# Ranks from comparisons with later tiles only, half of them taken from column sums on TensorE, with one eviction moved to ScalarE and the stages in a new order

## The chip, the cores and the metric

The kernel runs on one core of one Trainium2 chip. The metric is the device time of one execution in microseconds (us). Engines are called PE (TensorE), DVE (VectorE), ACT (ScalarE), POOL (GpSimd) and SP (SyncE, which here only issues DMAs).

## What is computed

Sixteen batches of 1024 rows with 256 features go through one layer of a graph attention network with two attention stages:

```
out = relu(x @ w1 + b1)                                   # 256 -> 512
h   = out @ Wf;  f1 = h @ a1;  f2 = h @ a2                # per batch, N = 1024
e   = leaky_relu(f1[:, None] + f2[None, :], 0.2)          # no mask
out = elu(elu(softmax(e) @ h)) + out
out2 = relu(out @ w2 + b2)                                # 512 -> 256
g   = out2 @ Wh;  second attention over g, masked by adj  # 1024 x 1024 mask
y   = layernorm(x + relu(elu(elu(softmax(e2) @ g)) + out2))
```

The first attention has no mask, and its logit depends on the sum f1[i] + f2[j] alone. The kernel therefore never makes its 1024 x 1024 matrix. It sorts the rows of h by f2, scales them by two exponentials, takes prefix sums from one end and suffix sums from the other, and picks for each row i the pair of sums at the place where f1[i] + f2[j] changes its sign.

## The kernel before

**One batch.** NT = 8 tiles of P = 128 rows, NQ = 4 quarters of 256 rows. `mlp1(b, q, h)` makes a half of the first layer for a quarter in PSUM bank h; `o1_evac` brings it to `o1f`, ACT for bank 0 and DVE for bank 1; `o1_high` (ACT) and `o1_low` (DVE) split it into a coarse and a fine part. `proj1(b, t, a)` multiplies tile t by half a of Wf with the two attention columns, twelve matmuls for each half; `h1_evac` brings half 0 by ACT (L952) and half 1 by DVE (L578) to `rows`, the one buffer for the 1024 rows of h (R = 516 columns).

**Ranks.** `columns` copies f1 and f2 of all tiles to `fc`; `f2_spread` (L324) has PE put f2 as one row on all partitions, `f2_copy` (L959) brings it to `f2row`. `rank(b, t)` on DVE compares the 128 values f2 of tile t, one on each partition, with the whole row: elements from the tile's own start on with "greater" (L605, 1024 to 128 elements wide), elements before it with "greater or equal" (L608, 128 to 896 wide), and equal ones of its own tile through a triangle `tri` (L613). Each writes 0/1 to `junk` and its count to `rk`. `places` adds the three counts to the index `idx1` (L622).

**Sort and sums.** `scatter` (POOL, L1206) writes the rows to DRAM in order of rank, eight indirect DMAs; `load_sorted` (SP, L188) reads them back to `rows`. For step s, `u_high` (ACT, L987), `u_low` (DVE, L636) and `v_parts` (DVE, L648, L651) make the scaled parts in `xb`; `sums_u`, `rest_u`, `sums_v`, `rest_v` (PE, L332 and L334) add them to two running sums in PSUM with triangular masks; `u_evac` and `v_evac` (ACT, L996, L1004) copy the state after each step to `stag`, two buffers for each of u and v, and `store_u`, `store_v` (SP, L197, L207) write it to the table `sums` in DRAM. `rest_u(s)` must wait for `u_evac(s)`. The next batch's `h1_evac` may not write `rows` before the last `u_low` and `v_parts`. `gather` (POOL, L1216) then reads for each row its sums, the DMA `got<-sums,idx`.

**Rest.** `gather_sum`, `exp1`, `elu1`, `g_transpose`, `g_sum`, `g_high`, `g_low` and `mlp2` make the second layer; `proj2` (PE, L401) and `h2_evac` (ACT, L1043) its projection; `g2_spread`, `g2_copy`, and per tile `logits` (DVE), `attend` (ACT), `p_transpose` (PE, L425), `p_copy` (ACT L1065 for half 0, DVE L719 for half 1), `agg` (PE, transposes L435 and product L437), `heads`, `exp2`, `elu2`, `norm_in`, `rstd`, `norm_out` the second attention and the norm. `load_res` and `store_out` (SP) bring the residual and take the result, two buffers `vb`.

**The order** is written out by hand, engine by engine, in a `body(i)` that holds work of up to four batches at once; each engine and the SP queue run strictly in that order, and semaphores hold them where data is not ready. There is no scheduler. Ahead of the loops SP issues all weight loads and the eight loads of `adj`, 512 KB each, and only then the first `load_x`. DVE splits all weights before its loop and makes the mask `noD` after its first body.

Of the kernel before, what the change touches and what calls it, by code (L numbers as in the profile page):

```python
# [17 lines left out]
P = 128  # L18
# [17 lines left out]
def gnn_layer_kernel(nc, xT, x, adj, adjT, w1, b1, w2, b2, wf, af, wh, ah, keep_dram, out):  # L36
# [19 lines left out]
    with ExitStack() as ctx:  # L56
        def sb(name, shape, dt):
# [14 lines left out]
        tri = sb("tri", [P, P], F32)  # L72
# [24 lines left out]
        junk = sb("junk", [P, N], U8)  # L97
# [34 lines left out]
        gfb = share[:, 4 * R:4 * R + N].rearrange("p (k n) -> p k n", k=KH)  # L132

        wfs = rows[:, 0:4, :].rearrange("p a n -> p (a n)")[:, 0:KH * H].rearrange("p (k n) -> p k n", k=KH)
        w2s = rows[:, 4:6, :].rearrange("p a n -> p (a n)")[:, 0:KH * O].rearrange("p (k n) -> p k n", k=KH)
# [3 lines left out]
                                         *(o1f[:, 1, m, :] for m in range(KH)))]  # L139
        junkw = junk[:, :].bitcast(BF16)  # L140
# [14 lines left out]
        ld_w0 ld_w1 ld_w2 ld_w3 ld_b ld_a ld_adj zrow st_zero made wa_done wh_done wl_done noD_done consts  # L155
# [4 lines left out]
        f2_row ranked rank_sum idx1_done signed idx2_done  # L160
# [3 lines left out]
        pe_m1a pe_m1b pe_h1a pe_h1b pe_f2 pe_u pe_uc pe_v pe_vc pe_q pe_m2 pe_h2 pe_g2 pe_pt0 pe_pt1 pe_ag  # L164
# [8 lines left out]
        def _(sp):  # L173
# [47 lines left out]
            def body(i):  # L221
                store_u(i + 1, 4)
                store_v(i + 1, 4)
                store_u(i + 1, 5)
                store_v(i + 1, 5)
                store_u(i + 1, 6)
                store_u(i + 1, 7)
                store_v(i + 1, 6)
                store_v(i + 1, 7)
                load_x(i + 3, 0)  # L230
                load_x(i + 3, 1)
                store_out(i, 0)
                load_res(i, 2)
                load_x(i + 3, 2)
                store_out(i, 1)
                load_res(i, 3)
                load_sorted(i + 2, 0)
                load_sorted(i + 2, 7)
                load_sorted(i + 2, 1)
                load_sorted(i + 2, 6)  # L240
                load_sorted(i + 2, 2)
                load_sorted(i + 2, 5)
                load_sorted(i + 2, 3)
                load_x(i + 3, 3)
                load_sorted(i + 2, 4)
# [4 lines left out]
                store_v(i + 2, 0)  # L250
                store_v(i + 2, 1)
                store_v(i + 2, 2)
# [19 lines left out]
            for i in range(-3, B):  # L272
                body(i)
# [1028 lines left out]
```

## Time and profile before

| | |
|---|---|
| time, median of 3 runs | 2239.21 us (2235.78 to 2248.29) |
| the profiled execution's own time | 2244.61 us |
| its span | 2242.9 us, 37044 instructions |
| busy share of PE, PE weight load, DVE, ACT, POOL | 85%, 78%, 80%, 61%, 18% |
| mean granted PE clock | 0.948 of full speed |

An engine's busy time is the union of its instructions. Those of PE are pipelined, so that successive matmuls overlap in the records and a fully packed PE shows 100%. Behind a row, in brackets, stands how long its engine was idle before it and which instruction ended that. The span is about 16 repetitions of one pattern of some 129 us with a lead-in and a tail; the clearest mark of a repetition is the DMA of the first gather of a batch.

### The profile page before, as it was taken

To read this page: it belongs to the slowest core of one execution; us is meant where nothing else is said; L and a number is where in the kernel's file an instruction comes from. 1 tells how busy PE (TensorE), PEld (TensorE's weight loads), DVE (VectorE), ACT (ScalarE), POOL (GpSimd) and SP (SyncE) were. 2 spreads that over 40 slices of the span, in tenths; PEclk is the share of its full clock that TensorE was granted. 3 is DMA by queue.
4 is the path that set the end of the run, shared out by engine and by line. 5 is a ranking of instruction groups with operands and counts; after the bars stand their busy time and mean duration, and the time that the engine had idled before them with its cause. 6 is when DMAs were issued, how large, how long until landed. Compare 5 with 4: busy or idle time off the path is not lost.

```text
span 2242.9 us, 37044 instructions
## 1 busy us (share of the span) xinstructions
PE 1913.8 (85%) x12160; PEld 1745.0 (78%) x12160; DVE 1791.7 (80%) x3905; ACT 1376.4 (61%) x2529; POOL 402.3 (18%) x426
## 2 busy tenths in 40 slices
PE   4586989989898999989899898989989898977765
PEld 3575888879787888978788897878879797876644
DVE  4456897979888788979889797888979798897754
ACT  1354766767576666757676666667666676666532
POOL 0111112122221212222220212222021222212100
PEclk9888999999999999999999999999999999989987
DMA  4252416143251614334160524425062433416100
GB/s 150 71 185 79 163 38 213 58 167 118 100 171 48 205 52 171 109 123 161 53 208 29 189 91 138 146 69 192 29 211 69 161 124 100 156 37 219 35 28 23
DMA packets 123329, 262.98 MB, mean 117 GB/s; under 512 B 13826, under 2 KB 30978, under 8 KB 123140
## 3 DMA queue, kind: packets, MB, share of 16 engines
q1 hardware_dynamic: 94468, 159.17, 20.8%
q0 software_dynamic: 28672, 101.47, 13.7%
q8 instruction: 98, 1.61, 0.3%
q14 instruction: 91, 0.75, 0.1%
HBM read 142.35 MB, written 118.23 MB: 116 GB/s over the span
## 4 chain that ended last, share of the span: by engine, by line
PE 46%; DVE 20%; DMA 13%; issue 11%; SPq 3%; POOL 3%; ACT 3%; POOLq 0%; DVEq 0%; ACTq 0%
PE pair L437 10%; PE pair L282 6%; PE pair L284 6%; PE pair L283 6%; DVE junk L605 5%; PE pair L300 5%; DMA sums<-share 4%; DVE junk L608 3%; DMA got<-sums,idx 3%; PE pair L425 3%; POOL sorted_rows L1206 3%; DMA out<-vb 3%; PE pair L373 3%; PE pair L332 2%; DVE xm L708 2%
## 5 line engine op out<-in xcount | busy, mean ns | idle before, releaser
L437 PE MATMUL pair<-h,pt 128*128 128x256 f32 x2048 | 518.5, 411 | 0.0
L437 PEld LDWEIGHTS pair<-h,pt 128*128 128x128 f32 x2048 | 418.6, 210 | 64.3
L282 PE MATMUL pair<-wfh,o1h 128*128 128x258 f32 x1024 | 312.7, 305 | 9.0 <-ACT rows L952 5.8
L300 PE MATMUL pair<-xf,w1f 128*128 128x256 f32 x1024 | 250.1, 392 | 63.4 <-DMA xf<-in_xT 25.1
L283 PE MATMUL pair<-wfl,o1h 128*128 128x258 f32 x1024 | 290.0, 283 | 0.0
L284 PE MATMUL pair<-wfh,o1l 128*128 128x258 f32 x1024 | 289.7, 283 | 0.0
L300 PEld LDWEIGHTS pair<-xf,w1f 128*128 128x128 f32 x1024 | 192.0, 196 | 90.8 <-issue 67.6
L1216 POOL DMA_INDIRECT got<-sums,idx x128 | 143.3, 1120 | 648.9 <-DMA sums<-share 430.0
L425 PE MATMUL pair<-ident,xm 128*128 128x128 f32 x1024 | 160.2, 280 | 62.6 <-ACT xm L1058 55.5
L282 PEld LDWEIGHTS pair<-wfh,o1h 128*128 128x128 f32 x1024 | 194.9, 190 | 12.3 <-issue 10.5
L1206 POOL DMA_INDIRECT sorted_rows<-rows,idx x128 | 144.6, 1130 | 314.7 <-DVE idx L622 279.9
L283 PEld LDWEIGHTS pair<-wfl,o1h 128*128 128x128 f32 x1024 | 195.4, 191 | 1.8
L284 PEld LDWEIGHTS pair<-wfh,o1l 128*128 128x128 f32 x1024 | 194.9, 190 | 0.0
L1058 ACT ACTIVATE xm<-xm,mn 128x1024 f32<-128x1024 f32 x128 | 146.3, 1143 | 67.7 <-DVE mn L711 67.5
L425 PEld LDWEIGHTS pair<-ident,xm 128*128 128x128 f32 x1024 | 123.8, 144 | 79.7 <-issue 63.9
L708 DVE SCALAR_TENSOR_TENSOR xm<-g2row,g1s 128x1024 f32<-128x1024 f32 x128 | 163.5, 1277 | 3.3 <-ACT g2row L1051 3.3
L711 DVE CUSTOM_DVE_ANT_0 xm<-xm,noD 128x1024 f32<-128x1024 f32 x128 | 156.8, 1225 | 4.4
L282 PE MATMUL pair<-xb,w2h 128*128 128x256 f32 x512 | 152.5, 298 | 3.8 <-DVE xb L554 3.8
L727 DVE TENSOR_SCALAR qb<-pair,rz 128x256 f32<-128x256 f32 x128 | 61.9, 484 | 117.4 <-PE pair L437 114.9
L987 ACT ACTIVATE xb<-rows 128x516 fp32r<-128x516 f32 x128 | 92.7, 725 | 96.8 <-DMA rows<-sorted_rows 95.1
L976 ACT ACTIVATE signs<-share,fc 128x1024 int8<-128x1024 f32 x128 | 146.4, 1144 | 6.6
L636 DVE SCALAR_TENSOR_TENSOR xb<-rows,xb 128x516 fp32r<-128x516 f32 x128 | 95.9, 750 | 62.2 <-ACT xb L987 61.5
(125 smaller groups left out, 4722.1 us busy)
## 6 DMA issues: line engine op xcount, KB each, us to landing
sums<-share SPq DMA_DIRECT2D x256, 258.0 KB, 2.7
rows<-sorted_rows SPq DMA_DIRECT2D x128, 258.0 KB, 4.1
xf<-in_xT SPq DMA_DIRECT2D x64, 256.0 KB, 3.9
vb<-in_x SPq DMA_DIRECT2D x64, 256.0 KB, 2.8
out<-vb SPq DMA_DIRECT2D x64, 256.0 KB, 2.7
o1f<-in_adj SPq DMA_DIRECT2D x4, 512.0 KB, 12.0
sorted_rows<-rows,idx POOLq DMA_INDIRECT x128, 3.1
got<-sums,idx POOLq DMA_INDIRECT x128, 5.1
```

The costliest lines, as they stand in the source:

```text
L282: nc.tensor.matmul(dst, ah_, bh_, start=start, stop=False)
L283: nc.tensor.matmul(dst, ah_, bl_, start=False, stop=False)
L284: return nc.tensor.matmul(dst, al_, bh_, start=False, stop=stop)
L300: mm = nc.tensor.matmul(bank[h][:, (m % 2) * Q:(m % 2 + 1) * Q], w1f[:, k, c], xf[:, q % 2, k, :], start=k == 0, stop=k == KF - 1)
L425: mm = nc.tensor.transpose(bank[6][:, c * P:(c + 1) * P], xm[:, t % 2, n * P:(n + 1) * P], ident[:, :])
L437: mm = nc.tensor.matmul(bank[7][:, 0:O], pt[:, t % 2, c * P:(c + 1) * P], h2[:, c, 0:O], start=c == 0, stop=c == NT - 1)
L708: dve.scalar_tensor_tensor(y, g2row[:, 0, :], g1s[:, t:t + 1], g2row[:, 1, :], ALU.add, ALU.min)\
L711: dve.tensor_tensor_reduce(y, y, noD[:, t, :], GROW, 3e38, ALU.add, ALU.min, mn[:, t:t + 1])\
L976: act.activation(signs[:, :], f2row, ACT.Sign, bias=fc[:, 0, t:t + 1], accum_out=sg[:, t:t + 1])\
L1058: act.activation(a, a, ACT.Exp, bias=mn[:, c], scale=-1.0, accum_out=zs[:, c]).then_inc(S["p_exp"], 1)
L1206: pool.indirect_dma_start(rows_d, bass.IndirectOffsetOnAxis(ap=idx1[:, t:t + 1], axis=0), rows[:, t, :], None).then_inc(S[f"st_row{t}"], 16)
L1216: pool.indirect_dma_start(got[:, t % 4, :], None, tab, bass.IndirectOffsetOnAxis(ap=idx2[:, t:t + 1], axis=0))\
```

## The change

Four things are done together.

1. **Half of the comparisons go.** Tile t is compared with the elements behind it only, 896 to 128 of them, and with its own tile under a strict triangular mask. The number of elements before the tile that rank ahead of it follows from the same 0/1 blocks, read by columns: `above` keeps the blocks in bf16, and the new `below(b, t)` has PE multiply each of the 8 - t blocks, as the stationary operand, by a column of ones, 36 matmuls of one column for a batch, into eight columns of bank 2. `places` takes base + counts - column sums; `base` is a constant.
2. **`h1_evac` of half 1** moves from DVE to ACT as `h1_evac_b`.
3. **New order** of the bodies on all five queues. The body is cut at another point and counted one batch further (a `body(i)` from -4 where there was -3), so the same depth of batches is under way.
4. **Lead-in.** The loads of `w2`, `wh`, `ah` and `adj` and their preparation come after the first body; `adj` lands in `got` in place of a half of `o1f`.

```diff
-                w.wait_ge(S["ranked"], 3 * NT * b + 3 * t)
-                dve.tensor_scalar(junk[:, d:N], f2row[:, d:N], f2, 0.0, ALU.is_gt, ALU.add,
-                                  accum_out=rk[:, 0, t:t + 1]).then_inc(S["ranked"], 1)
-                if t > 0:
-                    dve.tensor_scalar(junk[:, 0:d], f2row[:, 0:d], f2, 0.0, ALU.is_ge, ALU.add,
-                                      accum_out=rk[:, 1, t:t + 1]).then_inc(S["ranked"], 1)
+                w.wait_ge(S["pe_below"], NT * b + t - 1)
+                dve.scalar_tensor_tensor(above[:, c:c + P], f2row[:, d:d + P], f2, f(m_lt[:, :]),
+                                         ALU.is_gt, ALU.mult, accum_out=rk[:, 0, t:t + 1]).then_inc(S["above_ready"], 1)
+                if t < NT - 1:
+                    dve.tensor_scalar(above[:, c + P:c + N - d], f2row[:, d + P:N], f2, 0.0, ALU.is_gt, ALU.add,
+                                      accum_out=rk[:, 1, t:t + 1]).then_inc(S["above_ready"], 1)
...
-                w.wait_ge(S["ranked"], 3 * NT * b + 3 * t + 2)
-                dve.scalar_tensor_tensor(junk[:, d:d + P], f2row[:, d:d + P], f2, tri[:, :],
-                                         ALU.is_equal, ALU.mult, accum_out=rk[:, 2, t:t + 1]).then_inc(S["ranked"], 1)
...
+            def below(b, t):
...
+                w.wait_ge(S["above_ready"], 2 * NT * b + 2 * t + 2)
+                if t == 0:
+                    w.wait_ge(S["g_f"], NT * b)
+                for u in range(t, NT):
+                    c = (t % 2) * N + (u - t) * P
+                    mm = nc.tensor.matmul(bank[2][:, u:u + 1], above[:, c:c + P], ones1[:, :], start=t == 0 and u == 0,
+                                          stop=True, skip_group_check=True)
+                mm.then_inc(S["pe_below"], 1)
...
+                dve.tensor_tensor(rks[:, :], rks[:, :], base[:, :], ALU.add).then_inc(S["rank_sum"], 1)
                 w.wait_ge(S["rank_sum"], b + 1)
-                dve.tensor_tensor(idx1[:, :], rks[:, :], rk[:, 2, :], ALU.add).then_inc(S["idx1_done"], 1)
+                w.wait_ge(S["pe_below"], NT * b + NT)
+                dve.tensor_tensor(idx1[:, :], rks[:, :], bank[2][:, 0:NT], ALU.subtract).then_inc(S["idx1_done"], 1)
...
-                dve.tensor_copy(rows[:, t, C:R], bank[1][:, 0:C]).then_inc(S["h1_1"], 1)
+                act.activation(rows[:, t, C:R], bank[1][:, 0:C], ACT.Copy).then_inc(S["h1_1"], 1)
```

**Three places of the new order.** On PE, where f2 is spread, before (L324 the spread, L300 `mlp1`, L435 and L437 `agg`, L425 `p_transpose`):

```order
L324 MATMUL pair<-ident,fc 128x128 [waits fc_copied,h1_1]
L324 MATMUL pair<-ident,fc 128x128 x7
L300 MATMUL pair<-xf,w1f 128x256 [waits f2_row,ld_x0]
L300 MATMUL pair<-xf,w1f 128x256 x3
L300 MATMUL pair<-xf,w1f 128x256 [waits f2_row,ld_x0]
L300 MATMUL pair<-xf,w1f 128x256 x3
L435 MATMUL pair<-ident,o2f 128x128 [waits p_1,p_0,w2_done]
L435 MATMUL pair<-ident,o2f 128x128
L437 MATMUL pair<-h,pt 128x256 x8
```

and now (L329 the spread, L447 `p_transpose`, L457 and L459 `agg`, L342 `below`, L303 `mlp1`):

```order
L329 MATMUL pair<-ident,fc 128x128 [waits fc_copied,h1_1]
L329 MATMUL pair<-ident,fc 128x128 x7
L447 MATMUL pair<-ident,xm 128x128 [waits p_exp,p_1,g2_row]
L447 MATMUL pair<-ident,xm 128x128 x3
L457 MATMUL pair<-ident,o2f 128x128 [waits p_1,p_0,w2_done]
L457 MATMUL pair<-ident,o2f 128x128
L459 MATMUL pair<-h,pt 128x256 x8
L342 MATMUL pair<-ones,above 128x1 [waits g_f,above_ready]
L342 MATMUL pair<-ones,above 128x1 x7
L342 MATMUL pair<-ones,above 128x1 [waits above_ready]
L342 MATMUL pair<-ones,above 128x1 x6
L303 MATMUL pair<-xf,w1f 128x256 [waits f2_row,ld_x0]
```

An `agg` and a `p_transpose` now stand between the spread and the first work that needs its copy.

On DVE, the `p_copy` that this `agg` needs, before (L719, behind the ranks of three tiles):

```order
L605 TENSOR_SCALAR junk,rk<-share,fc 128x768 [waits ranked,f2_row]
L608 TENSOR_SCALAR junk,rk<-share,fc 128x256
L613 SCALAR_TENSOR_TENSOR junk,rk<-share,fc,tri 128x128 [waits ranked]
L719 COPY pt<-pair 128x512 [waits pe_pt1,pe_ag]
L605 TENSOR_SCALAR junk,rk<-share,fc 128x640 [waits ranked,f2_row]
```

and now (L742, well ahead of the first rank; between them stand L731 and L734, the logits of the last tile):

```order
L742 COPY pt<-pair 128x512 [waits pe_pt1,pe_ag]
L758 SCALAR_TENSOR_TENSOR qb<-eb,qb 128x256 [waits e2]
L760 TENSOR_TENSOR qb<-qb,pair 128x256 [waits q2]
L583 TENSOR_TENSOR xb<-share,xb 128x1024 [waits g_hi]
L606 COPY fc<-rows 128x16 [waits h1_1,h1_0]
L608 TENSOR_REDUCE fmx<-fc 128x1 [waits fc_copied]
L731 SCALAR_TENSOR_TENSOR xm<-g2row,g1s 128x1024 [waits g2_row,pe_pt1]
L734 ISA xm,mn<-xm,noD 128x1024 [waits l_relu]
```

Both that `p_copy` and the last logits now stand ahead of the ranks.

On PE, the projections `proj2`, which stood one by one between the sums (L401, before), stand ahead of them but for the last (L423, now), and a half `proj1` and two transposes are put between the sums instead. Now:

```order
L423 MATMUL pair<-whf,o2f 128x258 [waits h2_done,o2_f]
L423 MATMUL pair<-whf,o2f 128x258
L350 MATMUL pair<-xb,m_ge 128x258 [waits o2_f,v_lo]
L352 MATMUL pair<-xb,m_ge 128x258
L350 MATMUL pair<-xb,m_ge 128x258
L352 MATMUL pair<-xb,m_ge 128x258
L423 MATMUL pair<-whf,o2f 128x258 [waits h2_done,o2_f]
L423 MATMUL pair<-whf,o2f 128x258
L350 MATMUL pair<-xb,m_le 128x258 [waits idx1_done,u_lo]
```

On SP, `store_out` and `load_res` stood among the first stores of the sums; now a pair of them stands among the last:

```diff
-                store_out(i, 2)
-                load_res(i + 1, 0)
-                store_u(i + 2, 0)
-                store_u(i + 2, 1)
...
+                store_v(i + 2, 7)
+                store_out(i, 2)
+                store_u(i + 2, 6)
+                load_res(i + 1, 0)
+                store_u(i + 2, 7)
```

## Rows read from the trace of the kernel before

**Rows 1.** The profile's page, busy time, share and instructions of each engine
```profile
PE 1913.8 (85%) x12160; PEld 1745.0 (78%) x12160; DVE 1791.7 (80%) x3905; ACT 1376.4 (61%) x2529; POOL 402.3 (18%) x426
```

**Rows 2.** Chain that ended last: first gather of batches 0, 1, 15 (start, us, what)
```profile
141.63 5.36 DMA got<-sums,idx
...
253.24 4.42 DMA got<-sums,idx
...
2060.29 4.21 DMA got<-sums,idx
```

**Rows 3.** PE in order of time, one repetition (start, us, what, idle before, releaser)
```profile
1605.60 1.04 PE L324 MATMUL pair<-ident,fc 128*128 128x128 f32 x8
1607.90 3.69 PE L300 MATMUL pair<-xf,w1f 128*128 128x256 f32 x16 [1.26 <-ACT share L959]
1614.70 0.66 PE L435 MATMUL pair<-ident,o2f 128*128 128x128 f32 x2 [3.11 <-DVE pt L719]
1615.16 6.31 PE L437 MATMUL pair<-h,pt 128*128 128x256 f32 x16
...
1628.91 0.63 PE L425 MATMUL pair<-ident,xm 128*128 128x128 f32 x4 [2.00 <-ACT xm L1058]
...
1629.59 3.62 PE L437 MATMUL pair<-h,pt 128*128 128x256 f32 x16
...
1733.78 1.04 PE L324 MATMUL pair<-ident,fc 128*128 128x128 f32 x8
...
1757.08 1.04 PE L425 MATMUL pair<-ident,xm 128*128 128x128 f32 x4 [3.20 <-ACT xm L1058]
```

**Rows 4.** Busy time of each engine in stretches, with the granted clock of PE
```profile
core 0: us, PE busy (x) PEld busy (x) DVE busy (x) ACT busy (x) POOL busy (x), PEclk, DMA share, GB/s
1615.00:1623.00 8.00, 8.00 (x33) 6.75 (x32) 7.37 (x27) 3.62 (x10) 0.00 (x0) 0.65 0.01 2
...
1641.57:1671.05 29.48, 24.99 (x172) 22.70 (x171) 22.51 (x40) 22.77 (x43) 1.43 (x2) 1.00 0.63 218
1671.05:1727.00 55.95, 55.28 (x392) 52.24 (x391) 51.81 (x101) 39.69 (x73) 11.90 (x10) 1.00 0.35 110
```

**Rows 5.** DVE in order of time: first rank and the index
```profile
1607.79 1.28 DVE L605 TENSOR_SCALAR_CACHE_REDUCE junk<-share,fc 128x1024 uint8<-128x1024 f32 x1 [0.52 <-ACT share L959]
...
1624.27 0.17 DVE L622 TENSOR_TENSOR idx<-rks,rk 128x8 uint32<-128x8 f32 x1
```

**Rows 6.** DVE time of L608 alone over one repetition
```profile
1599.00:1727.60 128.60, 5.24 (x14) 0.97 0.37 124
```

**Rows 7.** Groups by form (count, busy us, mean ns of one, idle before)
```profile
L605 DVE TENSOR_SCALAR_CACHE_REDUCE junk<-share,fc 128x1024 uint8<-128x1024 f32 x16 | 20.5, 1279 | 10.5 <-ACT share L959 10.5
L578 DVE COPY rows<-pair 128x258 f32<-128x258 f32 x128 | 53.6, 419 | 17.6 <-PE pair L284 17.6
L952 ACT ACTIVATE rows<-pair 128x258 f32<-128x258 f32 x128 | 48.2, 377 | 78.0 <-PE pair L284 71.9 <-DVE noD L921 6.1
L324 PE MATMUL pair<-ident,fc 128*128 128x128 f32 x128 | 16.6, 273 | 0.5 <-DVE rows L578 0.5
L324 PEld LDWEIGHTS pair<-ident,fc 128*128 128x128 f32 x128 | 14.3, 137 | 0.7 <-DVE rows L578 0.7
```

**Rows 8.** The start of the sums: ACT, the SP queue, ACT in order of time
```profile
1641.57 0.72 ACT L987 ACTIVATE xb<-rows 128x516 fp32r<-128x516 f32 x1 [6.26 <-DMA rows<-sorted_rows]
...
1644.12 0.42 SPq L219 DMA_DIRECT2D out<-vb  x1
1649.38 0.33 SPq L213 DMA_DIRECT2D vb<-in_x  x1
...
1653.22 0.60 ACT L996 ACTIVATE share<-pair 128x516 f32<-128x516 f32 x1 [2.21 <-DMA sums<-share]
```

**Rows 9.** The lead-in, PE, DVE and SP in order of time
```profile
25.11 9.82 PE L300 MATMUL pair<-xf,w1f 128*128 128x256 f32 x32 [25.11 <-DMA xf<-in_xT]
...
40.59 2.49 DVE L921 TENSOR_SCALAR noD<-o1f 128x1024 uint8<-128x1024 int32 x4
...
110.28 0.76 DVE L636 SCALAR_TENSOR_TENSOR xb<-rows,xb 128x516 fp32r<-128x516 f32 x1 [11.31 <-ACT xb L987]
...
132.51 0.32 SPq L197 DMA_DIRECT2D sums<-share  x1
```

More of the change, by code:

```diff
@@ L379, in mlp2 @@
                     return
+                if b == 0 and q == 0:
+                    w.wait_ge(S["wl_done"], 5)
                 w.wait_ge(S["g_lo"], NQ * b + q + 1)
@@ new lines, in body @@
+                rest_v(i + 2, 6)
+                sums_v(i + 2, 7)
+                rest_u(i + 2, 6)
+                sums_u(i + 2, 7)
+                agg(i + 1, 0)
+                p_transpose(i + 1, 1, 0)
+                proj1(i + 3, 1, 0)
+                p_transpose(i + 1, 1, 1)
+                proj1(i + 3, 1, 1)
+                mlp1(i + 3, 2, 0)
+                agg(i + 1, 1)
+                p_transpose(i + 1, 2, 0)
+                mlp1(i + 3, 2, 1)
+                proj1(i + 3, 2, 0)
@@ new lines, in body @@
+                agg(i + 1, 4)
+                proj1(i + 3, 7, 0)
+                g_transpose(i + 2, 7)
+                p_transpose(i + 1, 5, 1)
+                proj1(i + 3, 7, 1)
+                mlp2(i + 2, 2)
+                f2_spread(i + 3)
+                p_transpose(i + 1, 6, 0)
+                agg(i + 1, 5)
+                below(i + 3, 0)
+                below(i + 3, 1)
+                mlp1(i + 4, 0, 0)
+                below(i + 3, 2)
+                p_transpose(i + 1, 6, 1)
+                below(i + 3, 3)
@@ new lines, in body @@
+                mlp1(i + 4, 0, 1)
+                below(i + 3, 4)
+                p_transpose(i + 1, 7, 0)
+                below(i + 3, 5)
+                below(i + 3, 6)
+                p_transpose(i + 1, 7, 1)
+                below(i + 3, 7)
+                agg(i + 1, 6)
+                mlp1(i + 4, 1, 0)
+                proj2(i + 2, 0)
+                mlp1(i + 4, 1, 1)
+                agg(i + 1, 7)
+                mlp2(i + 2, 3)
+                proj1(i + 4, 0, 0)
+                proj2(i + 2, 1)
@@ new lines, in body @@
+                g_sum(i + 2, 6)
+                g_sum(i + 2, 7)
+                p_copy(i + 1, 5)
+                elu2(i + 1, 4)
+                g_low(i + 2, 3)
+                columns(i + 3)
+                logits(i + 1, 7)
+                norm_in(i + 1, 3)
+                rank(i + 3, 0)
+                rank(i + 3, 1)
+                heads(i + 1, 5)
+                rank(i + 3, 2)
+                rank(i + 3, 3)
+                rank(i + 3, 4)
+                p_copy(i + 1, 6)
+                rank(i + 3, 5)
@@ new lines, in body @@
+                elu2(i + 1, 5)
+                rank(i + 3, 6)
+                rank(i + 3, 7)
+                shifts(i + 3)
+                places(i + 3)
+                norm_in(i + 1, 4)
+                p_copy(i + 1, 7)
+                o1_evac(i + 4, 0)
+                heads(i + 1, 6)
+                norm_in(i + 1, 5)
+                o1_low(i + 4, 0)
+                elu2(i + 1, 6)
+                norm_out(i + 1, 1)
+                heads(i + 1, 7)
+                o1_evac(i + 4, 1)
@@ L1260, in _ @@
             w.wait_ge(S["made"], 4)
-            for i in range(-3, B):
+            for i in range(-4, B):
                 body(i)
```

781 lines of the change are left out of this document (366 added, 415 removed).

## The prediction

> **What bounds the kernel now.** I read the page first. PE is busy 1913.8 us and DVE 1791.7 us of the span of 2242.9 us [rows 1]: two engines are close to full, neither is always full, so the question is where PE stands still. The chain that ended last gives the rhythm. The first gather of batch 1 starts at 253.24 us and that of batch 15 at 2060.29 us [rows 2]: 14 repetitions in 1807.05 us, 129.1 us each. Ahead of them lie 141.6 us to the first gather and 111.6 us to the second, behind them 182.6 us of tail.
>
> Then I took PE in order of time over one repetition, from one spread of f2 to the next, 1605.60 to 1733.78 us, 128.2 us [rows 3]. The reader is to look at the brackets. In the zone of the ranks PE waits 1.26 us for the copy of the spread row, 3.11 us for a `p_copy` that stands on DVE behind the ranks of three tiles, and 2.00 us for an `attend` whose logits stand on DVE behind all ranks: 6.4 us. The `agg` behind the second wait takes 6.31 us where one later takes 3.62 us [rows 3]; the granted clock is 0.65 in that stretch [rows 4], a mixture of the 1.2 and the 2.4 GHz level, after PE had hardly worked. That costs 2.7 us. In the sums, 1641.57 to 1671.05 us, PE is busy 24.99 of 29.48 us [rows 4], so it idles 4.5 us; in the 55.95 us behind them, 0.7 us. Together 14.3 us of 128.2 us are not packed work; 113.9 us are.
>
> **Part by part.** *Comparisons.* All seven forms of L608 go, 5.24 us a batch [rows 6], and the widest form of L605, 1.28 us [rows 7]; the others keep their widths, and the own-tile comparison stays one of 128 columns. With one small addition more in `places` (0.17 us, as L622 [rows 5]) and eight fewer reads of an accumulator, which are small, that is 6.4 to 7 us off DVE. Today 16.5 us lie between the first rank and the index [rows 5]; in the new order a `heads` and the small `shifts` stand among the ranks too, and the index waits for the last column sum, so I expect 12 to 13 us, about 4 us earlier.
>
> *Column sums on PE.* 36 matmuls a batch, each with its own 128 columns of weights and one moving column. No row shows such a one. The nearest are the transposes of the spread, which load 128 columns too: eight take 1.04 us [rows 3], and with the last one's 0.273 us [rows 7] off, the spacing is 0.11 us. That gives 3.9 us a batch, which I take. The low end is 0, if they fit into waits. The high end is a load and a multiplication in full one after the other, 0.137 + 0.273 us [rows 7], 14.8 us.
>
> The rows are of f32; the new weights are bf16. The Trainium skill ("TensorE: Matmul & The Clock Gate", section on weight-path perf modes) says that a load of 128 weights that are not FP32 is done in a fast way, measured at about twice the speed. By this rule the 36 would cost about 2 us a batch, an estimate from that page, and the forecast would be some 27 us lower. No row here shows a bf16 load, so the sum does without it.
>
> *Waits in the zone of the ranks.* All three have their cause moved: `agg` and a `p_transpose` now fill the time of the copy, `p_copy` and the last logits stand ahead of the ranks. I take the 6.4 us and the 2.7 us of low clock away and leave 0.5 us. What is late next: PE has now, from the spread to the first sums, two aggregations more or less as before, four `mlp1`, one `mlp2`, seven `proj2` and the column sums; I count 33 us by the rows' durations. The sorted rows come back at the old 35 us less about 4 (1606.64, the end of the spread, to 1641.57 [rows 3, 8]), 31 us, and 32 us after the first DVE step. The two are level, so a faster index would bring no more, and PE is the limit there.
>
> *Sums.* `proj2` moves ahead of the sums but for one, about 4.8 us; a `proj1` half and two transposes enter. So PE has some 18.5 us of work there in place of 25 us. If the stretch kept its 29.5 us, PE would idle 11 us. I don't think that it will: DVE and ACT were busy 22.5 and 22.8 us in it [rows 4], with work that partly moves away; `store_out` and `load_res`, which held the SP queue from 1644.12 to 1649.38 us and let ACT wait 2.21 us [rows 8], leave its start; and the sums of batch 0, without projections between them, ran from 110.28 us to the issue of a last u store at 132.51 us [rows 9], 22.2 us. I take 24 us, so 5.5 us of idle. `store_u(7)` is now queued behind a `load_res` that waits for an output to land, and the gather behind it; PE has some 20 us of other work before it needs that, so I cost it at nothing. If that cover is gone it costs up to 3 us a batch.
>
> *`h1_evac`.* 8 x 0.419 = 3.4 us a batch leave DVE, 8 x 0.377 = 3.0 us come to ACT [rows 7], which is busy 61% of the span. Its only waiter is the next `proj1`; hidden, nothing taken.
>
> *Sum of a repetition.* 113.9 packed + 3.9 column sums + 0.5 + 5.5 + 0.7 = 124.5 us, and 128.2 - 124.5 = 3.7 us. The mean repetition is 0.9 us longer than this one; the next one shows 3.20 us where this one shows 2.00 [rows 3], so these 0.9 us are of the same waits, and they go as well: 4.6 us x 14 = 64 us.
>
> *Lead-in and tail.* Today PE starts at 25.11 us, behind all loads, and DVE is done with `noD` at 43.1 us [rows 9]. Now x comes first, but `adj` is issued later, so `noD` ends a few us later, with more of batch 0 done around it. I take 6 us, between -5 and +15. The ranks of batch 0 stand bare on the path: 7 us. The second gather's interval holds one zone of ranks: 4 us. Tail: 0, between -5 and +5. Together 17 us.
>
> Sum: 64 + 17 = 81 us. The profiled execution's 2244.6 us becomes 2163.6; it lies 5.4 us above the median of the runs shown, and against the median 2239.2 it is **2158 us**. With the idle and column terms at their bounds the same case spans 2125 to 2190.
>
> **The rivals.** A measurement can tell 0.5%, 11 us, from no change.
>
> *Everything closes.* The sums shrink to their PE work and the column sums fit between. A repetition is then 113.9 + 2 + 1 = 117 to 119 us, 10 us less than 129.1: 140 + 17, so 2082 us. For it: DVE, freed of 10 us a batch. Against: the u and v chains go from PE to ACT and back sixteen times, whatever DVE does.
>
> *The sums keep part of their length.* With 27 us they leave 8.5 us idle, or the late `store_u(7)` costs its 3 us: a repetition is 127.5 us, 22 + 17, so 2200 us. If they keep all 29.5 us, idle is 11 us and a repetition 130 us: + 13 - 17, so 2235 us, no change. For it: the chain through ACT; against: the 22.2 us of batch 0.
>
> *The column sums don't pipeline* (slower). Bare loads and multiplications at 0.41 us each are 14.8 us a batch on a PE that has no slack: 124.5 - 3.9 + 14.8 = 135.4 us, + 88 - 17, so 2310 us. The point from which it decides: 4.6 + 17 / 14 + 3.9 = 9.7 us a batch, 0.27 us for each of the 36. For it: groups of only one to eight stand between other work. Against: all matmuls with new weights each in the rows overlap their loads.
>
> *The clock falls in the thinned sums* (slower). If PE idles 11 us there in longer pieces, the next `agg` and the work around it run at the low level, as now in the zone of the ranks; with 2.7 to 5.4 us on 130 us it is 133 to 135 us, + 55 to 85 - 17, about 2290 us. Against: the pieces of idle there are short today and the clock is 1.00 [rows 4]. The Trainium skill (same page, section on the HAM clock gate) has PE start from the low level and return to it when it is idle; the row with 0.65 agrees, and a gap as long as that one is what this rival needs.
>
> **How the numbers follow.** Forecast 2158 us: 0.57. Everything closes: 0.13. Part of the length kept: 0.14. All of it kept, no change: 0.07. Column sums that don't pipeline 0.04, clock 0.05. So faster 0.57 + 0.13 + 0.14 = 0.84, same 0.07, slower 0.09. For 8 in 10 the range leaves out the slower cases and the deep half of the first rival: 2095 to 2220 us.
>
> **What would show it.** Right: first gathers 123.5 to 126 us apart; no wait of `agg` for `p_copy` over 1 us and none of its stretches under clock 0.9; the index 12 to 13.5 us after the first rank; the sums in 23 to 26 us; `above` matmuls at 0.05 to 0.12 us from start to start. Wrong: sums of 28 us or more, `below` groups that wait for DVE or take over 0.2 us for each matmul, or a first gather later than 141 us.

## The result, and the profile after

The changed kernel takes 2015.9 us (median of 4 runs, 2015.0 to 2016.9); the kernel before took 2242.8 us beside it (2235.8 to 2248.3). The ratio is 0.899, 95% interval 0.896 to 0.902. Forecast were 2158 us, range 2095 to 2220: the direction was right, and the gain of 227 us is nearly three times the 81 us forecast.

The page of the changed kernel, busy time of each engine and the engines of the chain that ended last:

```profile
PE 1874.7 (93%) x12736; PEld 1721.3 (85%) x12736; DVE 1638.7 (81%) x3546; ACT 1407.8 (70%) x2657; POOL 353.4 (18%) x426
...
PE 78%; DMA 7%; DVE 7%; issue 3%; ACT 2%; SPq 1%; POOL 1%; POOLq 0%; DVEq 0%; ACTq 0%
```

PE has more instructions than before and less busy time [rows 1]: less of its work ran at the low clock (mean granted clock 0.976, before 0.948). The chain is now mostly PE itself (78%, before 46%). The first gathers of batches 0, 1 and 15, POOL in order of time (start, us, what, idle before and what ended it):

```profile
129.24 0.98 POOL L1256 DMA_INDIRECT got<-sums,idx  x1 [30.31 <-DMA sums<-share]
...
228.20 0.97 POOL L1256 DMA_INDIRECT got<-sums,idx  x1 [34.83 <-DMA sums<-share]
...
1853.44 1.04 POOL L1256 DMA_INDIRECT got<-sums,idx  x1 [31.29 <-DMA sums<-share]
```

A repetition takes (1853.44 - 228.20) / 14 = 116.1 us where it took 129.1 [rows 2], which is 182 us in 14. The profiled spans differ by 229.7 us (2242.9 and 2013.2). The rest is 11 us up to the first gather (it stood at 140.3 us; the row of batch 0 in [rows 2] is the gather behind it), 14 us to the second (99.0 in place of 112.9), and 23 us of tail (159.8 in place of 182.6).

**Three stretches.** One repetition falls into three stretches one after the other: **A** from the spread of f2 to the first matmul of the sums, **B** from there to the end of their last matmul, **C** from there to the next spread. All experiments below are read with them. First the kernel before, then the changed kernel, windows A, B, C (length; busy time of PE, PE's weight loads, DVE, ACT, POOL; granted clock; DMA share; GB/s):

```profile
1088.14:1126.36 38.22, 30.41 (x160) 26.17 (x158) 31.54 (x90) 22.52 (x44) 11.58 (x12) 0.91 0.33 110
1126.36:1153.26 26.90, 24.80 (x170) 22.79 (x171) 21.63 (x39) 20.96 (x39) 1.43 (x2) 1.00 0.59 209
1153.26:1215.88 62.62, 61.90 (x435) 58.43 (x433) 57.05 (x115) 42.25 (x77) 12.34 (x12) 1.00 0.31 98
```

```profile
1094.69:1127.50 32.81, 32.15 (x212) 28.45 (x211) 24.00 (x79) 24.65 (x50) 11.43 (x16) 1.00 0.35 117
1127.50:1148.15 20.65, 20.44 (x156) 19.29 (x155) 18.53 (x32) 17.28 (x30) 0.00 (x0) 1.00 0.68 240
1148.15:1210.10 61.95, 61.95 (x434) 58.32 (x433) 58.61 (x110) 45.92 (x87) 11.12 (x11) 1.00 0.36 116
```

PE idled 7.8 + 2.1 + 0.7 = 10.6 us in the first repetition and idles 0.7 + 0.2 + 0.0 = 0.9 us in the second. Of the busy 117.1 us before, some 3.3 were the cost of the low clock in A (0.91 over the stretch; two `agg` take 5.31 and 5.21 us there, not 3.62). Without them it is 113.8 us, and now 114.5 with 0.9 us of column sums. So PE's work is the same, and what went is its waiting and the low clock. A also took over work: `proj2` moved from B to A.

The zone of the ranks, PE in order of time:

```profile
1094.69 1.04 PE L329 MATMUL pair<-ident,fc 128*128 128x128 f32 x8
...
1096.22 3.62 PE L459 MATMUL pair<-h,pt 128*128 128x256 f32 x16
1099.68 0.52 PE L342 MATMUL pair<-ones,above 128*128 128x1 bf16 x15
...
1105.90 0.20 PE L342 MATMUL pair<-ones,above 128*128 128x1 bf16 x2 [0.66 <-DVE above L631]
...
1106.72 3.62 PE L459 MATMUL pair<-h,pt 128*128 128x256 f32 x16
```

and DVE, the first rank and the index:

```profile
1097.15 0.34 DVE L628 SCALAR_TENSOR_TENSOR above<-share,fc,m_lt 128x128 bf16<-128x128 f32 x1
...
1106.74 0.16 DVE L645 TENSOR_TENSOR idx<-rks,pair 128x8 uint32<-128x8 f32 x1
```

The waits of 1.26, 3.11 and 2.00 us [rows 3] are gone, the `agg` there takes 3.62 us, not 6.31, and the index comes 9.6 us after the first rank, not 16.5 [rows 5].

### The profile page after: what moved, and what is told of

It is laid out like the page before. It is cut to its first block, busy times and chain, and to the rows that moved or that the text cites. A ratio compares the mean times of both kernels' runs of the same rounds, so it can differ in the third digit from the quotient of the medians.

```text
span 2013.2 us, 38013 instructions
## 1 busy us (share of the span) xinstructions
PE 1874.7 (93%) x12736; PEld 1721.3 (85%) x12736; DVE 1638.7 (81%) x3546; ACT 1407.8 (70%) x2657; POOL 353.4 (18%) x426
## 4 chain that ended last, share of the span: by engine, by line
PE 78%; DMA 7%; DVE 7%; issue 3%; ACT 2%; SPq 1%; POOL 1%; POOLq 0%; DVEq 0%; ACTq 0%
PE pair L459 20%; PE pair L285 8%; PE pair L303 8%; PE pair L287 8%; PE pair L286 8%; PE pair L350 5%; PE pair L447 5%; PE pair L423 5%; PE pair L352 5%; PE pair L391 3%; DMA sums<-share 3%; PE pair L457 1%; DMA got<-sums,idx 1%; DMA out<-vb 1%; DVE above L631 1%
## 5 line engine op out<-in xcount | busy, mean ns | idle before, releaser
L459 PE MATMUL pair<-h,pt 128*128 128x256 f32 x2048 | 473.9, 385 | 0.0
L459 PEld LDWEIGHTS pair<-h,pt 128*128 128x128 f32 x2048 | 385.5, 193 | 51.0
L285 PE MATMUL pair<-wfh,o1h 128*128 128x258 f32 x1024 | 312.0, 305 | 20.3 <-DVE o1l L583 14.6
L303 PE MATMUL pair<-xf,w1f 128*128 128x256 f32 x1024 | 252.3, 392 | 20.9 <-DMA xf<-in_xT 13.0
L303 PEld LDWEIGHTS pair<-xf,w1f 128*128 128x128 f32 x1024 | 192.7, 195 | 45.6 <-issue 21.7
L447 PE MATMUL pair<-ident,xm 128*128 128x128 f32 x1024 | 159.2, 279 | 26.6 <-issue 11.3
L731 DVE SCALAR_TENSOR_TENSOR xm<-g2row,g1s 128x1024 f32<-128x1024 f32 x128 | 163.8, 1280 | 3.3 <-ACT g2row L1084 3.3
L734 DVE CUSTOM_DVE_ANT_0 xm<-xm,noD 128x1024 f32<-128x1024 f32 x128 | 156.8, 1225 | 4.4
L447 PEld LDWEIGHTS pair<-ident,xm 128*128 128x128 f32 x1024 | 118.2, 142 | 43.2 <-issue 27.9
L1244 POOL DMA_INDIRECT sorted_rows<-rows,idx x128 | 131.5, 1028 | 124.3 <-ACT bc L999 84.0
L285 PE MATMUL pair<-xb,w2h 128*128 128x256 f32 x512 | 148.8, 291 | 1.9 <-DVE xb L583 1.9
L287 PE MATMUL pair<-xb,w2l 128*128 128x256 f32 x512 | 144.0, 281 | 0.0
L286 PE MATMUL pair<-xb,w2h 128*128 128x256 f32 x512 | 143.8, 281 | 0.0
```

Of the source, the lines that this page charges most:

```text
L285: nc.tensor.matmul(dst, ah_, bh_, start=start, stop=False)
L286: nc.tensor.matmul(dst, ah_, bl_, start=False, stop=False)
L287: return nc.tensor.matmul(dst, al_, bh_, start=False, stop=stop)
L303: mm = nc.tensor.matmul(bank[h][:, (m % 2) * Q:(m % 2 + 1) * Q], w1f[:, k, c], xf[:, q % 2, k, :], start=k == 0, stop=k == KF - 1)
L447: mm = nc.tensor.transpose(bank[6][:, c * P:(c + 1) * P], xm[:, t % 2, n * P:(n + 1) * P], ident[:, :])
L459: mm = nc.tensor.matmul(bank[7][:, 0:O], pt[:, t % 2, c * P:(c + 1) * P], h2[:, c, 0:O], start=c == 0, stop=c == NT - 1)
```

## The experiments

Of the three parts (the new **order** on all engines with the lead-in, the new **ranks** with their column sums, **h1**'s second half on ScalarE) every combination was run, then single places. The table has, for each kernel, the median time, the mean length of a repetition between the gathers of batches 1 and 15, the means of A, B and C over the twelve repetitions that begin with the spread of batches 2 to 13, and the tail behind the first gather of batch 15. Single repetitions differ by up to 2 us in a stretch, more where the clock falls.

| kernel | us | repetition | A | B | C | tail |
|---|---|---|---|---|---|---|
| before | 2242.8 | 129.1 | 38.2 | 27.7 | 63.3 | 183 |
| order | 2221.8 | 130.0 | 40.4 | 20.9 | 68.8 | 156 |
| order, h1 | 2111.3 | 122.2 | 39.5 | 20.6 | 62.1 | 158 |
| order, ranks | 2130.9 | 123.1 | 34.0 | 20.6 | 68.3 | 159 |
| order, ranks, eviction later | 2085.2 | 120.4 | 34.1 | 20.8 | 65.4 | 156 |
| all three (changed kernel) | 2015.9 | 116.1 | 33.0 | 20.5 | 62.3 | 160 |
| h1 | 2250.5 | 129.5 | 38.4 | 27.7 | 63.6 | 181 |
| ranks | 2234.5 | 129.0 | 37.8 | 28.3 | 62.7 | 183 |
| ranks, h1 | 2243.0 | 130.3 | 38.1 | 29.0 | 63.6 | 187 |
| ranks with room | 2160.9 | 124.5 | 33.0 | 28.3 | 63.2 | 186 |
| proj2 ahead | 2288.9 | 131.7 | 43.9 | 25.2 | 62.9 | 187 |
| ranks with room, proj2 ahead | 2190.5 | 126.4 | 38.0 | 25.3 | 63.0 | 184 |
| the same, sums spaced | 2145.3 | 123.6 | 37.4 | 23.9 | 62.4 | 182 |
| ranks with room, sums spaced | 2200.9 | 126.5 | 33.2 | 31.0 | 62.3 | 186 |
| changed, proj2 back in B | 2107.3 | 122.3 | 31.0 | 28.5 | 62.3 | 159 |
| changed, sums as before | 2058.4 | 119.0 | 33.7 | 22.6 | 62.6 | 159 |
| changed, column sums eightfold | 2142.7 | 124.7 | 42.2 | 20.7 | 62.4 | 157 |
| changed, room, column sums later | 2028.0 | 117.4 | 34.5 | 20.8 | 62.2 | 160 |
| changed, room | 2014.2 | 116.4 | 33.1 | 20.7 | 62.4 | 159 |

### The parts, one at a time

*Order alone*: the changed kernel with `rank` and `places` as before, no `below`, and `h1_evac` on VectorE.

> New order of the bodies and new lead-in alone; ranks by full comparisons on DVE and the eviction of h1's second half on DVE, as before. Theory A (the order is what took the waits away, because DVE work that PE waits for now stands ahead of the ranks and the projections ahead of the sums): 2050 to 2100 us, ratio 0.915 to 0.94, repetition 119 to 121 us. Theory B (the 10 us a batch taken off DVE are what counts, the order alone does little): 2170 us or more. In both, PE still has 16 us of ranks on DVE to cover.

*Ranks alone*: the kernel before with the half comparisons; on PE `below` of tiles 0 and 1 behind `mlp1(i+3,0,1)`, 2 and 3 behind `agg(i,5)`, 4 behind `p_transpose(i,6,0)`, 5 to 7 behind `mlp2(i+1,3)`.

> The half comparisons and column sums alone, in the old order and lead-in (column sums put among the work beside the ranks). Theory A: the p_copy that PE waits for still stands behind three ranks and the logits behind eight, so the waits of 3.1 and 2.0 us shrink by a few us only: 2150 to 2190 us, ratio about 0.97. Theory B: 2100 us or less.

*h1 alone*, and *ranks and h1*: the kernel before with eight `h1_evac_b` on ScalarE in place of the eight on VectorE.

> Only the eviction of h1's second half moved to ScalarE, in the old order. Theory A: 2225 to 2245 us, ratio 0.995 to 1.0, since nobody waited for it on DVE. Theory B: 3.4 us a batch less on DVE show as 30 to 50 us.

> Both reliefs of DVE in the old order. Theory A: like the ranks alone, 2140 to 2190 us. Theory B: most of the whole gain, 2060 us or less.

Measured: ratios 0.989 (0.986 to 0.992), 0.995 (0.993 to 0.997), 1.003 (1.001 to 1.005) and 0.999 (0.997 to 1.001). No part alone gives what the whole gives (0.899). The order alone did as little as theory B said, but the two reliefs of DVE together did nothing either, so both theories that named one part fell. The stretches tell why for the order:

```profile
965.40:1005.81 40.41, 34.66 (x177) 29.70 (x175) 31.77 (x95) 24.59 (x49) 12.34 (x16) 0.87 0.29 97
1005.81:1026.50 20.69, 20.36 (x156) 19.30 (x155) 18.57 (x32) 17.38 (x30) 0.00 (x0) 1.00 0.69 236
1026.50:1095.12 68.62, 64.34 (x435) 59.89 (x433) 60.47 (x118) 43.81 (x79) 10.49 (x10) 0.98 0.33 105
```

B is as short as in the changed kernel and PE full. But A, with `proj2` in it, is 2.2 us longer than before, and C 5.5 us: the order alone wins 7 us and loses 8. Only the tail keeps its gain. For the ranks the trace shows a fault of my edit: DVE waited for PE to free a block, as in this row (DVE in order of time), so the index came no earlier than before (16.4 us after the first rank in the mean of twelve repetitions, before 16.5).

```profile
1220.28 0.35 DVE L629 SCALAR_TENSOR_TENSOR above<-share,fc,m_lt 128x128 bf16<-128x128 f32 x1 [5.00 <-PE pair L339]
```

### Two parts at a time, in the new order

```
 order, ranks:  + h1_evac(i + 3, t) on DVE      - h1_evac_b(i + 3, t) on ACT     (t = 0 to 7)
 order, h1:     rank, places as before          - below(i + 3, t)                (t = 0 to 7)
```

> The changed kernel with the second half of h1 evicted by VectorE again: new order and new ranks, 8 x 0.42 = 3.4 us a batch more on VectorE. Theory C (the order pays only when the ranks are short, and the ranks pay only in this order; the move of h1 is a small third): nearly all of the gain is there, 2015 to 2050 us, repetition 116 to 118.5 us. Theory D (in the new order every microsecond taken off VectorE returns as one, whichever it is): h1 is worth a third of the 14 us that lie between this order with the old ranks and the changed kernel, so a repetition of 119.5 to 121 us, 2070 to 2095 us.

> The changed kernel with the old ranks on VectorE and no column sums: new order and h1 on ScalarE. Theory C: stays near the order alone (2221.8 us), 2190 to 2225 us, repetition 128 to 130.5 us. Theory D: 3.4 to 5 us a repetition better than the order alone, 2140 to 2170 us, repetition 125 to 127 us.

Theory C fell, and D was nearer, but its prices were not the microseconds of work. In the new order, h1 is worth 7.8 us a repetition with the old ranks and 7.0 us with the new ones; the ranks are worth 6.9 and 6.1 us. The two nearly add up, and each acts mostly in its own stretch: the ranks in A (40.4 to 34.0, 39.5 to 33.0), h1 in C (68.8 to 62.1, 68.3 to 62.3). In the old order C has no such excess, and h1 buys nothing there.

Why is 3.4 us of work worth 7? The kernel with order and ranks, DVE and PE in order of time:

```profile
1270.96 0.43 DVE L607 COPY rows<-pair 128x258 f32<-128x258 f32 x1 [3.53 <-PE pair L287]
...
1273.43 0.66 PE L391 MATMUL pair<-ident,share 128*128 128x128 f32 x4 [2.60 <-DVE share L705]
```

In this in-order queue one of the eight evictions stood 3.5 us, waiting for its matmuls, with everything behind it, and PE then stood 2.6 us for the `elu1` (L705) behind it. PE waits these 2.6 us in each of the twelve repetitions, and the mean clock of C is 0.98, where the changed kernel has 1.00. That eviction was moved behind the next three operations (the expectation says four steps):

```
-                h1_evac(i + 3, 6)
                 elu2(i + 1, 3)
                 g_sum(i + 2, 5)
                 elu1(i + 2, 6)
+                h1_evac(i + 3, 6)
```

> The new order and the new ranks, h1's second half on VectorE, with one of its eight evictions (tile 6) four steps later on VectorE, behind the first elu1 of g's tile 6. In the kernel with it earlier, VectorE stands 3.5 us in it, waiting for the matmuls of that tile, and the stretch from the last sum to the next spread of f2 is 68.4 us where the changed kernel has 62.0. Theory E (a repetition is three stretches in a row, and an edit pays in the one where its engine holds PE): the 3.5 us come back in that stretch, 64.5 to 66 us, a repetition of 119.5 to 121 us, 2070 to 2095 us; what is left over the changed kernel is the 3.4 us of work. Rival (the work itself is the price, the wait would have been hidden): 2120 to 2135 us, as without the edit.

It hit: 2085.2 us, repetition 120.4, C 65.4. So of the 7.0 us, 2.7 belonged to that place, which I had chosen, and 4.3 remain for the 3.4 us of work. Their waits stand in the trace too: in C, PE still waits 0.8 us a repetition for these evictions (L607) and 0.8 us for a `g_low`, and ahead of the next spread now 0.6 us for `columns`. In the changed kernel's twelve repetitions none of these waits is left. DVE was not full in either kernel (60.3 of 67.2 us in a C of the kernel with order and ranks), so what costs is where the evictions stand, not a lack of time on DVE; whether a better place would make them free in the new order was not tried.

### The ranks in the old order, without the fault

```
+        slot = (0, 8, 0, 8, 13, 0, 6, 3)          # start of each tile's block, in 128 columns
-                w.wait_ge(S["pe_below"], NT * b + t - 1)
+                w.wait_ge(S["pe_below"], NT * b + (0, 0, 1, 2, 2, 3, 1, 3)[t])
```

and `below` of tile 2 ahead of `agg(i,5)`, of 3 to 7 behind `p_transpose(i,6,0)`.

> Kernel before with the half comparisons and the column sums, in the old order, as in the earlier kernel of that kind, but with room for the 0/1 blocks of most tiles at once and the column sums of tiles 3 to 7 together behind the p_transpose of tile 6, so that no rank waits for PE (it waited 7.9 us a batch there, and the index came 17.1 us after the first rank, no sooner than before). Theory E: the index 12 to 13 us after the first rank, the stretch from the spread to the first sum 38.2 -> 34 us, a repetition of 124 to 125.5 us, 2165 to 2190 us: the ranks pay in the old order too, and what failed was my placement. Theory C (only the new order lets them pay): no change, 2225 to 2245 us.

2160.9 us, ratio 0.960 (0.956 to 0.965). Windows A and B:

```profile
1041.41:1074.52 33.11, 29.66 (x197) 26.20 (x195) 25.27 (x75) 21.95 (x43) 10.87 (x12) 0.95 0.34 117
1074.52:1102.50 27.98, 24.77 (x170) 22.69 (x171) 21.87 (x39) 21.38 (x40) 1.43 (x2) 1.00 0.62 213
```

A falls by 5.2 us in the mean and B stays (28.3, before 27.7). The ranks pay in either order.

### What shortened the sums

*proj2 ahead*: in the kernel before, `proj2` of tiles 0 to 5 in front of the first sum, 6 and 7 behind the first two; `h2_evac` and `elu2(i,7)` moved with them.

> Kernel before with six of the eight proj2 moved from between the first sums to the place ahead of them (and their evictions by ScalarE with them), the other two behind the first two sums; nothing else. Theory E: PE idles there until the sorted rows are back, so they cost nothing, and the sums shrink by their 5.2 us or a little more: sums 28.2 -> 22 to 23 us, a repetition of 123 to 124.5 us, 2145 to 2185 us. Rival 1 (the chain of u and v through ScalarE holds the sums, work or no work between them): 2230 to 2245 us. Rival 2 (what is won is lost behind the sums on VectorE, as in the order alone): 2215 to 2235 us.

> The two edits before in one kernel. Theory E: 34 to 35 us to the first sum (now with some 34 us of work for PE in it, so PE is the bound), 22 to 23 us of sums, 62.6 us behind them: a repetition of 119 to 120.5 us, 2085 to 2110 us, so about two thirds of the whole gain from two local edits. If they hinder each other (the ranks' gain is used up by proj2): 2145 to 2165 us.

Both missed, the first on the other side (ratio 1.019, 1.016 to 1.022); the second, 2190.5 us, is slower than the ranks with room alone. Windows A and B of the first:

```profile
1101.73:1146.06 44.33, 35.53 (x184) 30.21 (x183) 33.66 (x94) 25.43 (x51) 11.79 (x12) 0.92 0.38 126
1146.06:1171.41 25.35, 20.62 (x148) 18.50 (x147) 19.72 (x35) 17.95 (x31) 0.89 (x2) 1.00 0.47 168
```

A grows by 6 us: most of its idle time (3.1 and 3.2 of 8.8 us) lies ahead of `agg` of tiles 5 and 6, not in front of the sums, and `proj2`, which from its second tile on must follow `agg` of tile 7, cannot reach it. B loses 4 us of work and gets only 2.5 us shorter, with 4.7 us of idle. It is what I had forecast for the changed kernel. The reverse, taking it out of the changed kernel:

> The changed kernel with the eight proj2 and their evictions by ScalarE put back between the first sums, as before the change. My prediction's reading (the u and v chains need the time, so work among them only fills it, while the work moved ahead of them fills the time until the sorted rows come): the wait ahead of the first sums grows by up to 4.8 us a batch and nothing returns in the sums, 2050 to 2090 us. Rival (PE has enough work in either place, the place of proj2 is not where the gain is from): 2010 to 2030 us.

2107.3 us, above both forecasts: the change's place for `proj2` is worth 6.2 us a repetition. A is 2.0 us shorter and B 8.0 us longer in the mean (windows A and B, and PE at the first sum):

```profile
1025.24:1056.07 30.83, 26.61 (x184) 23.46 (x182) 23.83 (x79) 22.86 (x44) 11.50 (x16) 0.98 0.36 124
1056.07:1085.67 29.60, 28.52 (x182) 26.33 (x183) 18.67 (x32) 19.64 (x35) 0.00 (x0) 0.91 0.47 168
...
1056.07 0.58 PE L350 MATMUL pair<-xb,m_ge 128*128 128x258 f32 x1 [3.45 <-DVE xb L674]
```

PE now waits in front of the sums, for the first parts of v, 3.1 to 5.1 us in the twelve repetitions. As forecast, `proj2` had filled the time until the sorted rows are back. What I had not forecast is the cost in B: PE idles only 1.1 us there, but it is busy 27.5 us in the mean, not 20.3, which is `proj2` and, behind such a wait, a lower clock (0.945 in the mean, 0.91 in this window).

Then the order of u and v inside the sums:

```
 before:  u0 v0 rest-u0 rest-v0 u1 v1 rest-u1 ...
 spaced:  v0 u0 rest-v0 v1 rest-u0 u1 rest-v1 ...
```

> The kernel before with the new ranks (room for the blocks) and proj2 ahead of the sums, and now the sums themselves in the changed kernel's order: v first, and two sums of the other side between a sum and the rest of its own (v0 u0 rest-v0 v1 rest-u0 u1 ...) where the old order had one (u0 v0 rest-u0 rest-v0 u1 ...), on PE, ScalarE, VectorE and the stores. Theory F (the old order of the sums holds them at 25 us whatever else is among them, with 4.7 us of idle once proj2 is gone; the spacing frees them): the sums 25.1 -> 20.5 to 21.5 us, a repetition of 122 to 123 us, 2115 to 2140 us. Rival (ScalarE and VectorE themselves hold the sums): 25 us, 2180 to 2195 us.

> As the last kernel, but with the eight proj2 left among the sums, as before the change: new ranks with room, and the spaced sums. Theory F: PE has 24.8 us of work in the sums and takes 25 to 25.5 us in place of 28, 33 us ahead of them, 63 behind: a repetition of 121 to 122 us, 2100 to 2125 us, better than with proj2 moved, because the stretch ahead of the sums has no idle left that proj2 could fill in this order. Rival: 28 us of sums, no change against 2160.9 us.

> The changed kernel with the old order inside the sums (u first, one sum of the other side between), everything else as changed. Theory F: the sums 20.6 -> 24 to 25.5 us, PE idle 4 to 5 us there, a repetition of 119.5 to 121 us, 2070 to 2095 us. Rival (in the changed kernel ScalarE and VectorE have less to do beside the sums, 16.8 and 18.5 us in 20.6, so the order does not matter): 2015 to 2030 us.

Theory F holds in two of three, and only in part. With `proj2` out, spacing takes 1.4 us off B and 2.7 off a repetition (2145.3 us, above the range forecast); closing them in the changed kernel adds 2.1 us to B and 2.9 to a repetition (2058.4 us, less than forecast). With `proj2` between them, spacing makes B 2.7 us longer, against the forecast. One window B of that kernel, and PE at its first sum:

```profile
961.26:992.43 31.17, 27.92 (x170) 25.63 (x171) 22.14 (x38) 20.77 (x38) 0.97 (x2) 0.89 0.54 193
...
961.26 0.39 PE L348 MATMUL pair<-xb,m_ge 128*128 128x258 f32 x1 [2.57 <-DVE xb L676]
```

PE waits 2.6 us in front of this B for the parts of v, and in it 2.1 us for a part of u and 1.15 us in three smaller waits. That is no more idle time in B than without the spacing (3.25 us here, 3.2 in the window above). What grew is the busy time, 27.9 us where it was 24.8, at a mean clock of 0.89, a mixture of the 2.4 and the 1.2 GHz level; in all twelve repetitions the clock of B lies between 0.89 and 0.95. So here the spacing was paid for in clock.

The last 3.4 us, from 23.9 us of B to 20.5, come from something else in the new order. In one B of the kernel with `proj2` ahead and spaced sums, PE's 3.5 us of idle are 2.05 us for ACT's evictions of u and 1.5 us for a `u_low` on DVE; which part of the new order removes these waits, no run here isolates.

### The column sums, and the last wait

```
+                for x in range(1, 8):
+                    for u in range(t, NT):
+                        ... matmul(bank[2][:, NT * x + u:NT * x + u + 1], above[:, c:c + P], ones1[:, :], ...)
```

> The changed kernel with each of the 36 column-sum matmuls of a batch issued eight times (seven times into spare columns), 252 more a batch. If they run at the 0.025 us from start to start that the trace of the changed kernel shows, and PE is the bound: 6.3 us a repetition more, 101 us over 16 batches, 2105 to 2125 us. If they fall into waits of PE: 2015 to 2040 us. If the 0.11 us that my prediction took is their true price and the trace flatters them: 27.7 us a batch more, above 2400 us.

2142.7 us, 18 us above the range of the first case. Two groups of one tile, PE in order of time:

```profile
1061.40 1.54 PE L343 MATMUL pair<-ones,above 128*128 128x1 bf16 x56
1062.81 0.34 PE L347 MATMUL pair<-ones,above 128*128 128x1 bf16 x8
1063.01 1.36 PE L343 MATMUL pair<-ones,above 128*128 128x1 bf16 x49
```

From 1061.40 to 1063.01 us there are 64: 0.025 us each. The repetition grew by 8.65 us, 0.034 us for each of the 252. At 0.025 us they are 6.3 us; the rest stands beside a low clock in A, 0.90 in the mean of twelve repetitions (1.00 in the changed kernel), with PE idle only 0.2 us. The index came 16.5 us after the first rank in the repetition of these rows, because DVE waited 6.2 us for blocks.

*The changed kernel with room for the blocks*, once with the column sums a step later on PE, once where the change has them:

> The changed kernel with room for more 0/1 blocks and the column sums one step later on PE, so that PE does not wait for the comparison of tile 1 (0.7 us in each repetition, its largest wait). If PE is the bound there and the sorted rows still come in time: 11 us less, 2003 to 2008 us. If the return of the sorted rows is level with PE, the later index gives it back: 2013 to 2020 us.

> The changed kernel with room for more 0/1 blocks, and the column sums where the change has them. The kernel with the later column sums won 5.2 us up to the second gather (126.8 + 96.2 us in place of 129.2 + 99.0) and lost 1.3 us in each repetition (index 11.3 us after the first rank, not 9.8). If the lead-in's gain is from the ranks of batch 0 not waiting for PE, and the loss from the late index: first gather near 127 us, repetition 116.1 us, 2008 to 2014 us. If both are from the place of the column sums: 2014 to 2019 us, no change.

Later column sums: 2028.0 us (ratio 0.903), above both forecasts. The index comes 1.5 us later and A grows by 1.5 us, so the return of the sorted rows is level with PE's work. Room alone: 2014.2 us, ratio 0.8945 (0.893 to 0.896), an interval that touches that of the changed kernel; the repetition is 116.4 us and the first gather stands at 131.0 us, not near 127. I count it as the same, and no version here beats the changed kernel.

## Why the prediction was wrong

**Ledger of a repetition.** Packed work 113.9 us: right, 114.5 with the 0.9 us of column sums in it. The 6.4 us of waits in the zone of the ranks and 2.7 us of low clock go, 0.5 us left: right, 0.7 us, one wait for a block. *Column sums 3.9 us*: **mis-sized**, 36 x 0.025 = 0.9 us. *Sums with 5.5 us idle*: **the step that failed most**, 0.2 us. I had 18.5 us of work in a stretch of 24; it is 20.4 us of work in 20.65. So 3.4 us of the error lie in the length and 1.9 in the work. The 18.5 did not even follow from my own numbers: 25 less 4.8 is 20.2, and the `proj1` half comes on top (the two transposes stood among the sums before, too). With the 0.7 us of idle behind the sums, now 0, the three make 3.0 + 5.3 + 0.7 = 9.0 us; the mean repetition lies only 8.4 us under 124.5, since it is 0.7 us longer than the one of these windows (116.1 and 115.4).

**What was wrong in that step.** I said that the u and v chains go through ACT whatever DVE does and hold the sums. In the old order something does hold them: the kernel with `proj2` ahead shows 25.4 us with 4.7 us idle, nearly my term. But in the B shown only 1.9 us of these are waits for ACT's evictions; 2.8 us are waits for DVE (`v_parts`, `u_low` and `g2_scaled`). The change altered the chain itself, spacing u and v so that PE has another sum while ACT evicts. I had moved the work and kept a length read from the old order (24 us, by the 22.2 us of batch 0 [rows 9]). The spacing explains 1.4 us of B in one kernel and 2.1 in the other, and the cause of the remainder stays open. "Everything closes" was the rival that came nearest (117 to 119 us, 2082 us in all); I gave it 0.13 on an argument from the old order, and even it lies 66 us above the measured time.

**h1 at nothing.** Right in the old order (1.003), wrong for the change: without it the new order loses 115 us. In the old order PE does not wait for these evictions in C, in the new one it waits for them and for what stands behind them on DVE. I named no price for the cover gone; it was 4 to 7 us a repetition.

**Index.** 12 to 13 us expected, 9.6 found. My bound of PE work ahead of the sums, 33 us, was right (32.2), and so was "the two are level": the kernel with later column sums shows it.

**Lead-in and tail.** 13 us to the first gather: 11, but of other parts than I had added up. The first gather stands at 140.6 us with the order and its lead-in alone (before 140.3), so my 6 us for the lead-in did not show; the ranks bring it to 134.1, near my 7 us, and h1, which I had at nothing, to 129.2. That sum was right by luck. Second interval 4: 14, it shrinks like a repetition, since it holds B and C too. Tail 0: 23, **not seen**. All kernels with the new order have a tail of 156 to 160 us and all with the old one 181 to 187, so it belongs to the order. The two tails, before and changed, from the first gather of batch 15 to the end:

```profile
2060.29:2242.90 182.61, 116.26 (x554) 95.37 (x554) 109.08 (x230) 73.21 (x137) 19.51 (x24) 0.86 0.14 44
```

```profile
1853.44:2013.20 159.76, 108.97 (x546) 88.91 (x544) 105.18 (x223) 70.73 (x131) 15.12 (x24) 0.87 0.16 52
```

PE idles 51 us in place of 66, and is busy 7 us less. I gave the tail no working, only a 0; it is one batch alone, whose `p_transpose`, `p_copy` and `agg` wait for each other in whatever order the queues give them. Which steps make the difference was not tried. *The sum of the errors:* 8.4 x 14 = 118, 8 net ahead, 23 behind, together 149 of the 229.7 us between the spans.

**The slower rivals.** The column sums pipeline, at a tenth of the point from which they would have decided (0.27 us). PE didn't thin out in the sums, and the clock is 1.00 in all three stretches.

**The price of a column sum.** The spacing is 0.025 us where I took 0.11 from transposes, which differ in their weights (f32) and in their moving columns (128). The Trainium skill ("TensorE: Matmul & The Clock Gate", weight-path perf modes) has bf16 weights loading at about twice the speed of f32. The records show 97 ns for L342's loads and 136 ns for the f32 ones of L329, a ratio of 1.4. The section of the same page of the Trainium skill on the back-to-back issue gap, which I had not used, puts an issue floor of about 25 ns under matmuls of up to 64 columns. The groups above agree with it, here with new weights for each matmul.

## What to carry to other kernels

Cut a repetition at two or three points of the bounding engine and price each edit in the stretch where it acts: parts that look worthless alone (0.989, 0.995, 1.003) can make 0.899 together when one shortens a stretch at the cost of another. Where a change reorders a dependent chain, do not carry over the old length of that chain; count the bounding engine's work in the stretch, and ask what still forces it to wait. And an operation in an in-order queue costs its wait as well as its work, so before an edit is called worthless, look whether it was placed where it stands and waits: twice here, a placement of mine hid a gain (the ranks in the old order) or raised a price (7.0 us for h1 where 4.3 were left after one move).

## What the hardware showed that I had not expected

Matmuls with one moving column and 128x128 bf16 weights of their own start 0.025 us apart (15 in 0.38 us, 64 in 1.61 us), though each record says 0.165 us and each weight load 0.097 us: the records overlap, and only the distance between starts counts. Waits in front of the sums stood beside a low clock in them (PE between its two levels of 2.4 and 1.2 GHz). With waits of 3.1 to 5.1 us there, B ran at a mean clock of 0.90 to 0.94 in nine of twelve repetitions of the kernel with `proj2` back, and at 1.00 in three; in the changed kernel, without such a wait, it ran at 1.00 in all twelve. So such a wait can cost more than its own length, but doesn't always. And in the kernel with eightfold column sums the clock of A was 0.96 with PE busy in all of its 39.7 us, and 0.81 in the A of another repetition. That A, and a part of it, whose clock was at the lower of the two levels throughout:

```profile
926.00:970.80 44.80, 44.80 (x465) 39.55 (x463) 24.53 (x79) 24.85 (x50) 12.27 (x16) 0.81 0.29 100
935.10:952.20 17.10, 17.10 (x206) 14.60 (x205) 7.39 (x33) 5.02 (x11) 1.91 (x3) 0.50 0.05 17
```

A busy PE is no warrant of the high level.
